# A gated cross-attention and mixture-of-experts layer: 13 pairs of expert weights on chip in place of 9, with a new order of prologue, drain and tail

### Which function is being tuned?

```python
x = x + tanh(g_xattn) * attention(layernorm(x), ctx, ctx, wq, wk, wv, wo)   # 256 keys per query
t = layernorm(x)                                   # 1024 x 256
scores = softmax(t @ gate.T)                       # 64 experts in 8 groups
topk_w, topk_i = top 6 of the 3 best groups
slot = expert * 96 + min(position in expert, 95)   # overflow lands in the last slot
buf[slot] = t[token]
out = (silu(buf @ Wg.T) * (buf @ Wu.T)) @ Wd.T     # per expert, inner width 176
y = sum over 6 of out[slot] * topk_w
shared = (silu(t @ Sg.T) * (t @ Su.T)) @ Sd.T      # inner width 352
x = x + tanh(g_ffn) * (y + shared)
```

### What does the change do?

A pair's three matrices now lie in one block of 2,432 words a partition (`w_pair`), loaded in three DMAs cut by partitions. Nine blocks have their own place, and four more (the annex) lie over the fill pattern, the zeros, x, the attention weights and the attention tiles, which share one tensor `front`; the first of these is loaded once the fill and the zeros are written out, the others once all `x1` are formed. 19 pairs are refilled in the loop, and the last refill is issued behind pair 24 instead of pair 27. The statistics of tiles 2 to 7 move behind the first tile, the clearing of the weight pads moves from VectorE to GpSimd. Shared-expert products of three tiles are put between the last attention steps and use three sets of banks instead of two. In the tail the accumulators are read in the order 3, 2, 1, 0 and the overflow products and sums go in pairs of tiles.

```diff
-WRING = 18
-WLOADS = WRING // LOAD
+PAIR_GU = LOAD * KD * GU
+PAIR_D = LOAD * D
+BLOCK = PAIR_GU + 2 * PAIR_D
+BLOCKS = 9
+ANNEX = 4
+WLOADS = BLOCKS + ANNEX
+SH_SETS = 3
+REFILL_STEP = 3
+ANNEX_AT = (0, X_AT, X_AT + BLOCK, X_AT + 2 * BLOCK)
+LAST_ACCS = (0, 1, 2, 0, 1, 0, 1, 0)
+LAST_READ = 0
+READ_ORDER = (3, 2, 1)
 def acc_of(e):
-    return e % NACC if e < E - 4 else e % 2
+    return e % NACC if e < E - len(LAST_ACCS) else LAST_ACCS[e - E + len(LAST_ACCS)]
 def refills(m):
-    return [i + WLOADS for i in range(PAIRS - WLOADS) if i + i * 5 // (PAIRS - WLOADS - 1) == m]
+    return [i + WLOADS for i in range(PAIRS - WLOADS) if i + i // REFILL_STEP == m]
...
+        def w_block(q):
+            return w_ring[:, q, :] if q < BLOCKS else front[:, ANNEX_AT[q - BLOCKS]:ANNEX_AT[q - BLOCKS] + BLOCK]
...
         def sh_banks(b):
-            return ((0, 1), (4, 6))[b % 2] if b < SH_EARLY else ((6, 7), (0, 1))[b % 2]
+            return ((4, 0), (1, 2), (3, 5))[b % SH_SETS] if b < SH_EARLY else ((6, 7), (0, 1))[b % 2]
...
             def load_weights(n):          # SyncE
-                to = slice(q * LOAD, (q + 1) * LOAD)
-                sp.dma_start(gu_ring[:, to, :, :]..., w_gu[n]).then_inc(w_in[q], 16)
-                sp.dma_start(d_main[:, to, :]..., w_d[n, 0:MAIN, :]).then_inc(w_in[q], 16)
-                sp.dma_start(d_rem[0:REM, to, :]..., w_d[n, MAIN:M, :]).then_inc(w_in[q], 16)
+                for p0, p1, words in ((0, REM, BLOCK), (REM, MAIN, PAIR_GU + PAIR_D), (MAIN, P, PAIR_GU)):
+                    sp.dma_start(w_block(q)[p0:p1, 0:words], w_pair[n, p0:p1, 0:words]).then_inc(w_in[q], 16)
...
-            for n in range(4, WLOADS):
+            for n in range(4, BLOCKS):
                 load_weights(n)
             sp.wait_ge(slots_empty, 32)
+            sp.wait_ge(accs_empty, 16 * NACC)
+            load_weights(BLOCKS)
+            sp.wait_ge(x1_ready, B)
+            for n in range(BLOCKS + 1, WLOADS):
+                load_weights(n)
             sp.wait_ge(x95_ready, 1)
...
-            for k in (2, 3, 0):
+            for k in READ_ORDER:
                 sp.wait_ge(added[k], 16 * adds_of(k))
                 sp.dma_start(acc_sb[k], acc_v[k]).then_inc(acc_in[k], 16)
...
             pool.wait_ge(cst, CONSTANTS)  # GpSimd
+            g.memset(w_ring[REM:REM_PAD, :, PAIR_GU + PAIR_D:BLOCK], 0.0).then_inc(pads_ready, 1)
...
-            for t in range(-1, B + 1):    # TensorE
+            for t in range(-1, B):
...
             shared_up(0)
+            turn_x2(B - 2)
+            turn_probs(B - 1)
+            positions(B - 3)
+            logits(B - 2)
+            attend(B - 1)
+            shared_rest(0)
+            attended(B - 1)
+            shared_up(1)
+            shared_rest(1)
             turn_x2(B - 1)
             positions(B - 2)
             logits(B - 1)
-            shared_up(1)
+            shared_up(2)
+            shared_rest(2)
             positions(B - 1)
             shared_down(0)
...
-            dve.wait_ge(x_rest, 16)       # VectorE
-            ln1_stats(FIRST, B)
-            ln1_shift(FIRST, B)
             for t in range(B + 2):
...
+                if t == B + 1:
+                    V.tensor_tensor(later[:, :, :], carry[:, B:B + 1, :].to_broadcast([P, B, E]), carry[:, 1:B + 1, :],
+                                    ALU.subtract).then_inc(later_ready, 1)
+                    shared_h(0)
...
-                if t < 2:
-                    half = slice(t * WRING // 2, (t + 1) * WRING // 2)
-                    V.memset(d_rem[REM:REM_PAD, half, :], 0.0).then_inc(pads_ready, 1)
+                if t == 0:
+                    dve.wait_ge(x_rest, 16)
+                    ln1_stats(FIRST, B)
+                    ln1_shift(FIRST, B)
...
+            for q in range(BLOCKS, WLOADS):
+                V.memset(w_block(q)[REM:REM_PAD, PAIR_GU + PAIR_D:BLOCK], 0.0).then_inc(annex_pads, 1)
...
+            add_acc(READ_ORDER[0], 0, B, 0)
+            shared_h(SH_EARLY)
+            add_acc(READ_ORDER[1], 0, B, 1)
+            shared_h(SH_EARLY + 1)
+            add_acc(READ_ORDER[2], 0, B, 2)
             for n in range(PARTS):
+                add_overflow(n)
+                finish(n)
```

More of the change, by code:

```diff
@@ L50 @@
 SH_EARLY = 6
+SH_SETS = 3
 CONSTANTS = 11
 PAIRS = E // LOAD
-ACC_AT = 12
+ACC_BLOCK = 6
+REFILL_STEP = 3
 FILL_ROWS = 6
@@ L59 @@
 PART = B // PARTS
+ZEROS_AT = FILL_ROWS * ROW
+X_AT = ZEROS_AT + 4 * D
+W4_AT = X_AT + B * D
+ATT_AT = W4_AT + 4 * KD * D
+FRONT_END = ATT_AT + 16 * D
+ANNEX_AT = (0, X_AT, X_AT + BLOCK, X_AT + 2 * BLOCK)
+LAST_ACCS = (0, 1, 2, 0, 1, 0, 1, 0)
+LAST_READ = 0
+READ_ORDER = (3, 2, 1)
 def acc_of(e):
-    return e % NACC if e < E - 4 else e % 2
+    return e % NACC if e < E - len(LAST_ACCS) else LAST_ACCS[e - E + len(LAST_ACCS)]
 def adds_through(e):
@@ L85, in refills, with build @@
 def refills(m):
-    return [i + WLOADS for i in range(PAIRS - WLOADS) if i + i * 5 // (PAIRS - WLOADS - 1) == m]
+    return [i + WLOADS for i in range(PAIRS - WLOADS) if i + i // REFILL_STEP == m]
 def expert_stages(s):
     return s < E, 1 <= s <= E, 2 <= s
-def build(nc, x, ctx, ctxT, w4, gateT, g_both, w_gu, w_d, sguT, sdT, out):
+def build(nc, x, ctx, ctxT, w4, gateT, g_both, w_pair, sguT, sdT, out):
     slot_rows = nc.dram_tensor("slot_rows", [SLOTS, ROW], F32, kind="Internal").ap()
@@ L118, in build, with att_tile, att_pair, att_halves @@
         key_base = sb("key_base", [P, E])
-        fill = sb("fill", [P, FILL_ROWS, ROW])
-        zeros = sb("zeros", [P, 4 * D])
+        front = sb("front", [P, FRONT_END])
+        fill = front[:, 0:ZEROS_AT].rearrange("p (r c) -> p r c", c=ROW)
+        zeros = front[:, ZEROS_AT:X_AT]
+        x_sb = front[:, X_AT:W4_AT].rearrange("p (b d) -> p b d", d=D)
+        w4_sb = front[:, W4_AT:ATT_AT].rearrange("p (n k d) -> p n k d", n=4, k=KD)
+        def att_tile(n):
+            return front[:, ATT_AT + n * D:ATT_AT + (n + 1) * D]
+        def att_pair(n):
+            return [att_tile(2 * n), att_tile(2 * n + 1)]
+        def att_halves(n):
+            return [t.rearrange("p (k n) -> p k n", k=2) for t in att_pair(n)]
         below_last = sb("below_last", [P, 1])
@@ L126, in build @@
         th = sb("th", [P, 2])
-        x_sb = sb("x_sb", [P, B, D])
         ctxT_sb = sb("ctxT_sb", [P, KD, B, S])
         ctx_all = sb("ctx_all", [P, B, D])
-        w4_sb = sb("w4_sb", [P, 4, KD, D])
         gateT_sb = sb("gateT_sb", [P, KD, E])
@@ L134, in build, with of_expert, gu_of, d_main_of @@
         sdT_sb = sb("sdT_sb", [P, 3, D])
-        gu_ring = sb("gu_ring", [P, WRING, KD, GU])
-        d_main = sb("d_main", [MAIN, WRING, D])
-        d_rem = sb("d_rem", [REM_PAD, WRING, D])
+        w_ring = sb("w_ring", [P, BLOCKS, BLOCK])
+        def w_block(q):
+            return w_ring[:, q, :] if q < BLOCKS else front[:, ANNEX_AT[q - BLOCKS]:ANNEX_AT[q - BLOCKS] + BLOCK]
+        def of_expert(e, at, size):
+            at += e % LOAD * size
+            return w_block(e // LOAD % WLOADS)[:, at:at + size]
+        def gu_of(e):
+            return of_expert(e, 0, KD * GU).rearrange("p (k c) -> p k c", k=KD)
+        def d_main_of(e):
+            return of_expert(e, PAIR_GU, D)[0:MAIN, :]
+        def d_rem_of(e):
+            return of_expert(e, PAIR_GU + PAIR_D, D)[0:REM_PAD, :]
         st1, mv1, ln_of1, rstd1 = sb("st1", [P, B, 6]), sb("mv1", [P, B, 2]), sb("ln_of1", [P, B]), sb("rstd1", [P, B])
@@ L141, in build @@
         st2, mv2, lnv, rstd2 = pair("st2", [P, 6]), pair("mv2", [P, 2]), pair("lnv", [P, 1]), pair("rstd2", [P, 1])
[L142 to L147, removed]
+        xn, v, probs = att_pair(0), att_pair(1), att_pair(2)
+        xnT, qT, kT, pT, oT = (att_halves(n) for n in range(3, 8))
         nmax = pair("nmax", [P, 1])
@@ L150, in build @@
         rsum = pair("rsum", [P, 1])
-        pT = pair("pT", [P, 2, P])
-        oT = pair("oT", [P, KD, P])
         x1 = sb("x1", [P, B, D])
@@ L198, in build @@
         r_sb = sb("r_sb", [E, D])
-        acc_sb = [x_sb[:, :, :],
-                  w4_sb[:, :, :, :].rearrange("p n k d -> p (n k) d"),
+        acc_sb = [x_sb,
+                  front[:, W4_AT:ATT_AT].rearrange("p (b d) -> p b d", d=D),
                   ctxT_flat.rearrange("p (b d) -> p b d", d=D),
-                  gu_ring[:, ACC_AT:ACC_AT + 3, :, :].rearrange("p n k c -> p (n k c)")[:, 0:B * D].rearrange(
-                      "p (b d) -> p b d", d=D)]
+                  w_ring[:, ACC_BLOCK, 0:B * D].rearrange("p (b d) -> p b d", d=D)]
         ps_xnT = bank[0][:, 0:D].rearrange("p (k n) -> p k n", k=KD)
@@ L216, in build @@
         ps_left = bank[7][:, E:2 * E]
-        ps_later = bank[2][:, :].rearrange("p (b e) -> p b e", b=B)
-        ps_x95 = bank[5][0:E, 0:D]
+        ps_later = bank[6][:, :].rearrange("p (b e) -> p b e", b=B)
+        ps_x95 = bank[7][0:E, 0:D]
         def ps_owT(n):
-            return bank[3 + 4 * n][0:E, :]
+            return bank[6 + n][0:E, :]
         def sh_banks(b):
```

(166 more changed lines are left out.)

3 lines of the change are left out of this document (removed).

### What did one profiled run look like?

How to read it: one execution, slowest core, us unless ns; L and a number is a source line. 1 busy time by engine, 2 the same in 40 slices (tenths; PEclk the granted TensorE clock), 3 DMA queues, 4 the chain that set the end, 5 groups by cost and what they waited for, 6 DMA issues and landing times.

```text
span 313.2 us, 5827 instructions
## 1 busy us (share of the span) xinstructions
PE 265.7 (85%) x1870; PEld 232.7 (74%) x1871; DVE 154.0 (49%) x756; ACT 97.0 (31%) x268; POOL 140.9 (45%) x134
## 2 busy tenths in 40 slices
PE   7499778687786477999999999999999999979950
PEld 2388667677675465888889898989888898968830
DVE  4335743543555442326455555555454555533466
ACT  5245423433331301122333333333333333323100
POOL 3000073373475474001565656566665575377300
PEclk9879885985989969999999999999999999999996
DMA  6999999999932121401999999999999999984885
GB/s 225 410 420 402 250 253 393 414 319 317 315 125 73 66 88 43 117 0 29 282 287 319 253 303 290 230 301 293 254 298 264 264 275 253 265 165 80 246 226 192
DMA packets 38829, 75.15 MB, mean 240 GB/s; under 512 B 5104, under 2 KB 24950, under 8 KB 38800
## 3 DMA queue, kind: packets, MB, share of 16 engines
q1 hardware_dynamic: 29056, 62.83, 64.8%
q0 software_dynamic: 9472, 11.90, 18.4%
q10 hardware_dynamic: 272, 0.07, 0.1%
HBM read 50.82 MB, written 24.97 MB: 242 GB/s over the span
## 4 chain that ended last, share of the span: by engine, by line
PE 61%; DMA 12%; DVE 9%; issue 6%; another core or an unknown queue 6%; ACT 3%; SPq 1%; POOL 1%; DVEq 0%; POOLq 0%
PE bank L634 22%; PE bank L644 7%; PE bank L643 7%; DMA rows<-slot_rows 4%; DMA acc<-ctx_all,tok 3%; PE bank L438 3%; PE bank L620 3%; PE bank L533 3%; DMA x_sb<-in_x 3%; PE bank L549 2%; DMA x_sb<-acc 2%; PE bank L456 2%; PE bank L509 2%; PE bank L540 1%
## 5 line engine op out<-in xcount | busy, mean ns | idle before, releaser
L421 POOL DMA_INDIRECT acc<-ctx_all,tok x64 | 91.1, 1423 | 85.1 <-issue 38.7
L634 PE MATMUL bank<-xT,gu_ring 128*112 128x96 f32 (+1 forms) x768 | 89.4, 266 | 0.6 <-DVE xT L977 0.6
L634 PEld LDWEIGHTS bank<-xT,gu_ring 128*112 128x112 f32 (+1 forms) x768 | 84.0, 183 | 0.9 <-issue 0.8
L410 POOL DMA_INDIRECT slot_rows<-rows,slot x48 | 47.1, 982 | 71.4 <-issue 47.7
L990 DVE TENSOR_TENSOR h<-sg,bank 112x96 f32<-112x96 f32 x64 | 16.3, 255 | 53.8 <-ACT sg L776 29.4
L776 ACT ACTIVATE sg<-bank 112x192 f32<-112x192 f32 x64 | 21.1, 330 | 65.7 <-PE bank L634 60.7
L784 ACT ACTIVATE ctx_all<-bank,wslot 96x256 f32<-96x256 f32 x64 | 30.1, 470 | 34.3 <-PE bank L644 23.4
L643 PE MATMUL bank<-d_main,h 112*96 112x256 f32 x128 | 38.3, 380 | 0.1
L644 PE MATMUL bank<-d_rem,h 96*96 96x256 f32 x128 | 38.2, 379 | 0.0
L977 DVE COPY xT<-bank 128x192 f32<-128x192 f32 x64 | 22.9, 358 | 11.0 <-PE bank L620 2.3
L644 PEld LDWEIGHTS bank<-d_rem,h 96*96 96x96 f32 x128 | 20.9, 163 | 6.9
(11 more groups left out here) (141 smaller groups left out, 334.6 us busy)
## 6 DMA issues: line engine op xcount, KB each, us to landing
gu_ring<-in_w_gu SPq DMA_DIRECT2D x32, 704.0 KB
d_main<-in_w_d SPq DMA_DIRECT2D x32, 224.0 KB
slot_rows<-fill SPq DMA_DIRECT2D x2, 3264.0 KB, 18.7
rows<-slot_rows SPq DMA_DIRECT2D x32, 204.0 KB
d_rem<-in_w_d SPq DMA_DIRECT2D x32, 128.0 KB
acc<-zeros SPq DMA_DIRECT2D x4, 1024.0 KB
acc<-ctx_all,tok POOLq DMA_INDIRECT x64
ctxT_sb<-acc SPq DMA_DIRECT2D x1, 1024.0 KB, 6.8
```

The lines of the kernel that those rows point to most:

```text
L410: g.indirect_dma_start(out=slot_rows, out_offset=bass.IndirectOffsetOnAxis(ap=slot[:, b, k:k + 1], axis=0), in_=rows[:, b, :], in_offset=N ...
L421: g.indirect_dma_start(out=accs[k], out_offset=bass.IndirectOffsetOnAxis(ap=tok[:, e:e + 1], axis=0), in_=y[:, e % YRING, :], in_offset=No ...
L634: ins = mm(ps_gu(e % 2)[0:m, c, :], gu_ring[:, e % WRING, k, m0:m0 + m], xT[e % 2][:, k, :], start=(k == 0), stop=(k == KD - 1))
```

### How fast was the old version?

| what | value |
|---|---|
| median of 3 runs | 317.26 us (313.85, 317.57, 317.26) |
| the profiled execution: time, span | 314.97 us, 313.2 us |
| TensorE busy | 265.7 us, 85% of the span |
| TensorE weight load, VectorE, ScalarE, GpSimd busy | 74%, 49%, 31%, 45% |
| moved by DMA | 75.15 MB, mean 240 GB/s |
| chain that ended last, by engine | PE 61%, DMA 12%, DVE 9%, issue 6% |
| gate and up products, L634 | 89.4 us busy, 768 products |
| indirect adds to the accumulators, L421 | 91.1 us of GpSimd, 64 of them |

### What happened to the run time?

Slower: a run takes 4.7% more time than it did.

The changed kernel takes 332.44 us (median of 10, 326.66 to 337.09) against 314.73 us (median of 10) for the kernel before: a ratio of 1.047, with an interval of 1.040 to 1.054. It is slower. Medians count all executions; ratios and their intervals leave disturbed ones out. The profiled execution took 331.26 us, its span is 329.5 us.

The account below looks back on a forecast made before the run. Three stages were taken to set the time: attention with routing, the expert loop from 142 us, and the drain behind its last product. Gains of 11 + 2 + 4 = 17 us gave 299 us against 317.26, between 292 and 307.

Parts of the forecast that it names:

- The expert loop runs on TensorE back to back, and the change leaves those products alone; 4.2 MB leave a full DMA, so 2 us of stall go.: In the expert loop: products stay about 2.27 us an expert, 19 pairs refilled instead of 23, a row-read stall of about 2 us goes.
- 13 to 15 us ahead of the loop, less 3: 11 us.: Ahead of the loop: it begins near 127 us instead of 142.0, less some 3 us of held-up routing, 11 us gained.
- The 4 us of the earlier first normalisation: At the start: the wait for the second load of x and the 1.98 us pad clearing move away, 4 us gained.
- the 3 us that had been allowed for the inserted blocks: Last routing steps: inserted blocks and four pad clearings on VectorE hold them up by some 3 us.
- the loop was to follow the rows by 3 us: Start of the expert loop: with shared-expert work moved, it follows the rows by some 3 us, near 130 us.
- three blocks: Attention drain: three blocks of the shared-expert work on TensorE that the loop waits for go into the drain's gaps.
- 4 us less behind the loop.: Drain: last scatter-adds (10.39 us for two) and 6.23 us accumulator read meet less traffic, three accumulators read earlier; 4 us less.
- The strongest way to no gain: Annex loads slow row scatters, inserted blocks delay routing, loop starts near 140 us, drain keeps its adds: about 315 us.
- Slower: Whole kernel: the outcome that the changed kernel is slower, given a chance of 0.02.
- the three terms: Gains forecast ahead of the loop, in it and behind it: 11 + 2 + 4 = 17 us.

### Why was the prediction wrong?

The measured outcome has one main cause, which the prediction did not price: the change recut each pair's weight load from three DMAs by matrix, the largest onto all 128 partitions, to three DMAs by partitions (0-63, 64-111, 112-127). The engines stayed as busy and moved 220 in place of 258 GB/s in the loop. With the cut by matrix put back and everything else kept, the kernel takes 306.97 us instead of 332.44; with the cut alone put into the gate and up load of the kernel before, that kernel takes 334.46 us instead of 312.06.

How it works can be read from the weight rows. A row of 5,632 bytes takes 229 ns when its DMA spans all partitions, 348 ns when it goes to a half (0-63 or 64-127), and 229 ns when it goes to 64 alternate partitions. So it is not the row's length and not the number of rows in a DMA, but which rows go together. Two things change with that, the partitions written and the places in DRAM read, and no run separates them; what follows speaks for the partitions. The Trainium skill's page "SBUF — State Buffer", section "Door 1: The DMA port swizzle", states the map behind it: partitions 0 to 63 all lie on 8 of 16 ports, 64 to 127 on the other 8, and it gives 196 GB/s for 64 partitions against 328 for 128 at 1 MiB. The traces agree in kind; the steady rows here, 348 against 229 ns, are a factor of 1.5. By the same map the alternate partitions reach all ports, as the 229 ns bear out. The ports themselves appear in no trace.

Point by point:

- **"The expert loop runs on TensorE back to back, and the change leaves those products alone; 4.2 MB leave a full DMA, so 2 us of stall go."** This is the step that failed. The loop took 163.9 us in place of 147.1. The products were left alone, but what feeds them was not: the load of a pair was counted in bytes, and a weight byte had become about 1.4 times as dear (70 ns of a DMA engine's time for 1,000 bytes in place of 50). GpSimd waited 48.0 us for earlier adds in place of 17.8, ScalarE 33.5 us for free places in place of 4.3. TensorE's gaps then cost it clock as well: behind three of them it ran for about 3.4 us at the lower level (1.2 GHz), 0.96 in the mean against 1.00. With the cut put back the mechanism is as forecast: the loop takes 144.9 us, 2.2 less than before, and TensorE never waits for rows.
- **"13 to 15 us ahead of the loop, less 3: 11 us."** It gave 4.4 us, and 5.7 with the cut put back. The 4 us of the earlier first normalisation came: the second tile's transposes start at 9.9 us in place of 14.5. A wait for the second load of ctx, until 34.0 us, took only a part of the lead, as the sixth tile's routing products still start at 78.7 us in place of 84.2. Those of the last tile start at 102.2 in place of 103.1 us, and the last row scatter at 118.95 in place of 121.1. So 3.3 of 5.5 us were lost over the last two tiles, about the 3 us that had been allowed for the inserted blocks; the granted clock was also lower there (0.76 from 90 to 104 us in place of 1.00, about half of the time at the lower level, 1.2 GHz), and no run separates the two. The term that was too large is the other one: the loop was to follow the rows by 3 us, and it began 12.3 us behind the issue of the row reads (137.6 and 125.3 us), where it had been 15.3. Of the "three blocks" of shared work put between the attention steps, two had stood ahead of the last tile's ranking before too; one moved. So TensorE still worked off three more blocks and all six down products behind that ranking, one after the other up to the loop.
- **"4 us less behind the loop."** It became 3.9 us more, and 1.2 less with the cut put back. In the changed kernel five adds stood in a chain of 18.70 us where two took 10.39. Also, the last but one accumulator is now added in one piece of 2.30 us behind its read, with four overflow sums of 0.75 us after it, and this lies at the very end.
- **The strongest way to no gain** (annex loads slow the scatters, the loop starts near 140 us, 315 us in all) was not what happened. The loop did start near 137 us, but that was worth a gain, and the last scatter began 2.2 us earlier than before, though the annex loads were issued from 95.8 us on. "Slower" had been given a chance of 0.02, and no way to it was named.

In sum, without the recut the three terms came to 5.7 + 2.2 + 1.2 = 9.1 us by the profiled executions, where 17 were forecast; by the medians it is about 5 us (306.97 and 312.06, a ratio of 0.985). The 17 us taken off 317.26 also give 300 us and not the 299 that was forecast, and over ten runs the kernel before takes 314.73 us. What the four annex pairs bring by themselves was not tried.

### What carries over to other kernels?

Cut a large load by columns or by matrix, as here, not by ranges of partitions; where the partitions must be cut, try alternate ones. The Trainium skill's page "DMA: Bandwidth & Descriptors", section "Rules for kernel authors", advises one transfer onto 128 partitions over two onto disjoint halves; the loops here agree, 147.1 us with one transfer and 160.6 us with halves, but two transfers onto alternate partitions cost the loop nothing (144.9 us). When a diff touches how a load is issued, price it by the duration of its packets and not by its bytes alone: where the DMA share was near 1, weight bytes 1.4 times as dear made the loop 11% longer. And look where a block of work stood before counting its move as a gain.

### What did the runs show of the hardware that had not been expected?

- A DMA onto one half of the partitions costs about half as much again a row under steady load from DRAM: 348 against 229 ns for 5,632 bytes. One onto 16 partitions, queued between two others, took 414 ns in the loop.
- Longer rows cost no more a byte between these two lengths: 9,728 bytes took 368 ns on all partitions, 26 bytes a ns, against 25 for 5,632 bytes in 229 ns.
- The rows of the indirect adds (1,024 bytes) took 102 ns in the changed kernel and 101 before: they were not slower themselves, they came later. The Trainium skill's page "DMA: Bandwidth & Descriptors", section "Back-pressure in remote DMA", says for transfers between cores that stalled writes also stall a DMA engine's other queues; the 48.0 us of waiting for adds fit that, though no run here looks inside an engine.
